# A third bank pair for the turned blocks, and earlier row factors for three blocks, in the first stage of a two-layer attention and sign-weight block

### What does this kernel compute?

```python
x = x + layernorm(attn(layernorm(x)))       # x: (8, 2048, 2048) fp32
x = x + layernorm(ffn(layernorm(x)))

def attn(x):                                 # 16 heads of 128
    q, k, v = split(x @ w_qkv, 3)            # per head: 2048 x 384
    q, k = layernorm(rope(q)), layernorm(rope(k))    # over the 128 of a head
    a = tril((q @ k.T) ** 4)
    return concat_heads((a / a.sum(-1)) @ v) @ w_out
def ffn(x):                                  # weight -> sign(w) * mean|w| of its row
    return x @ binarize(weight).T + bias
```

### What was edited?

The eight banks now give three places for a turned half block: the two halves of P0, and the upper half of P1 (PV), which the attention uses later. Half n goes to place n mod 3, still after copy n-2. ScalarE's step k copies halves 2k-5 and 2k-4, that is the second half of block k-3 and the first of block k-2, in place of both halves of block k-2. VectorE's factors of blocks 1, 2 and 3 come ahead of the statistics of the next block; those of the other blocks stay behind them.

```diff
--- before.py
+++ after.py
@@ -224,6 +224,8 @@
         PQ = [P1[:, i * 512:(i + 1) * 512] for i in range(2)]
         PV = P1[:, 1024:2048]
 
+        TURN = [P0[:, 0:1024], P0[:, 1024:2048], PV]
+
         C_ZERO, C_I128, C_I2048, C_EPS, C_TWO, C_ONE = 0, 1, 2, 3, 4, 5
 
         def cp(col):
@@ -420,9 +422,10 @@
                 if 0 <= m < MC:
                     w.wait_ge(lnc, m + 1)
                     for half in range(2):
-                        w.wait_ge(xev, 2 * (m - 1) + half + 1)
+                        n = 2 * m + half
+                        w.wait_ge(xev, n - 2)
                         for kc in range(8 * half, 8 * half + 8):
-                            mm = t.matmul(P0[:, kc * 128:(kc + 1) * 128],
+                            mm = t.matmul(TURN[n % 3][:, kc % 8 * 128:(kc % 8 + 1) * 128],
                                           LNC[:, (m % 2) * E + kc * 128:
                                               (m % 2) * E + (kc + 1) * 128],
                                           IDENT[:], start=True, stop=True)
@@ -569,13 +572,15 @@
 
 
             for k in range(MC + 4):
+                if 2 <= k <= 4:
+                    factors(k - 1)
                 if k < MC:
                     w.wait_ge(d_x[k % 5], 16 * (k // 5 + 1))
                     w.wait_ge(xag, k)
                     for nb in range(4):
                         v.bn_stats(XST[:, nb * 6:nb * 6 + 6],
                                    XIN[k % 5][:, nb * 512:(nb + 1) * 512]).then_inc(xst, 1)
-                if 2 <= k <= MC:
+                if 4 < k <= MC:
                     factors(k - 1)
                 if k < MC:
                     w.wait_ge(xst, 4 * (k + 1))
@@ -760,12 +765,10 @@
                              ACTF.Identity).then_inc(vp, 1)
 
             for k in range(MC + 4):
-                if 2 <= k < MC + 2:
-                    for half in range(2):
-                        w.wait_ge(xtr, 2 * (k - 2) + half + 1)
-                        o = (k - 2) * E + half * 1024
-                        s.activation(LNXT[:, o:o + 1024],
-                                     P0[:, half * 1024:(half + 1) * 1024],
+                for n in (2 * k - 5, 2 * k - 4):
+                    if 0 <= n < 2 * MC:
+                        w.wait_ge(xtr, n + 1)
+                        s.activation(LNXT[:, n * 1024:(n + 1) * 1024], TURN[n % 3],
                                      ACTF.Identity).then_inc(xev, 1)
                 if 1 <= k <= MC:
                     m = k - 1
```

### What does the profiler show before the change?

One profiled execution on the slowest core, in us unless ns is written; L12 is line 12 of the kernel. 1 busy time (PEld: TensorE's weight loads), 2 busy tenths in 40 slices (PEclk: granted clock), 3 DMA queues, 4 the chain that ended last, 5 costly groups with the idle time before them and its releaser, 6 DMA issues.

```text
span 1519.4 us, 31652 instructions; the slowest of 8 cores (1512.8 to 1519.4 us)
## 1 busy us (share of the span) xinstructions
PE 1408.8 (93%) x9256; PEld 809.9 (53%) x9256; DVE 1173.5 (77%) x3196; ACT 790.1 (52%) x1642; POOL 182.5 (12%) x374
## 2 busy tenths in 40 slices
PE   2779999999999999999999999867999999999996
PEld 1455566666666666566666666544444444444442
DVE  4978788888888878878888888765577777777777
ACT  3860677767767777777777777677000100101001
POOL 1000111211211111102112112212100000000000
PEclk9999999999999999999999999978999999999998
DMA  9644333623614624434335237955843243342222
GB/s 250 226 98 75 68 60 66 114 50 71 119 36 85 109 46 85 82 66 91 65 68 107 53 67 124 147 93 150 262 109 111 96 140 98 111 138 84 97 56 83
DMA packets 181734, 154.14 MB, mean 101 GB/s; under 512 B 164384, under 2 KB 164384, under 8 KB 173376
## 3 DMA queue, kind: packets, MB, share of 16 engines
q0 software_dynamic: 15840, 89.73, 24.9%
q1 hardware_dynamic: 165728, 62.40, 19.1%
HBM read 132.19 MB, written 29.36 MB: 106 GB/s over the span
## 4 chain that ended last, share of the span: by engine, by line
PE 54%; DVE 26%; issue 8%; DMA 6%; ACT 3%; SPq 1%; DVEq 1%; POOL 0%; ACTq 0%; POOLq 0%
PE P L405 22%; PE P L497 13%; PE P L511 12%; PE P L456 4%; PE P L439 4%; DVE QN L625 3%; DMA KFM<-QN 3%; DVE T L542 3%; DVE QR L552 3%; DVE QST L559 2%; DVE T L545 2%; DMA AFM<-xb 2%; DVE OUTH L656 2%; DVE XST L576 2%; DVE XB L667 1%
## 5 line engine op out<-in xcount | busy, mean ns | idle before, releaser
L405 PE MATMUL P<-WH,LNXT 128*128 128x384 bf16 x4096 | 758.3, 327 | 14.2 <-ACT VPAD L759 10.5
L405 PEld LDWEIGHTS P<-WH,LNXT 128*128 128x128 bf16 x4096 | 394.9, 98 | 276.1 <-issue 30.2
L797 ACT ACTIVATE XB<-P 128x512 bf16<-128x512 f32 (+3 forms) x640 | 330.5, 521 | 13.9 <-PE P L439 11.2
L802 ACT ACTIVATE S4B<-XB 128x512 bf16<-128x512 bf16 (+3 forms) x379 | 219.5, 579 | 54.6 <-ACT XB L797 1.7
L439 PE MATMUL P<-QFM,KFM 128*128 128x512 bf16 (+3 forms) x640 | 225.9, 358 | 7.5 <-DVE KFM L637 4.5
L511 PE MATMUL P<-SW,L2F 128*128 128x512 fp8e4 x1024 | 223.3, 379 | 0.8 <-DMA L2F<-LN2C 0.8
L497 PE MATMUL P<-LNXT,WH 128*128 128x512 bf16 x1024 | 223.3, 379 | 0.1
L511 PEld LDWEIGHTS P<-SW,L2F 128*128 128x128 bf16 x1024 | 100.0, 98 | 122.0 <-issue 1.2
L497 PEld LDWEIGHTS P<-LNXT,WH 128*128 128x128 bf16 x1024 | 100.2, 98 | 120.7 <-issue 0.2
L848 POOL TENSOR_TENSOR S4B<-S4B,TRI 128x128 bf16<-128x128 bf16 x160 | 76.3, 478 | 703.4 <-ACT S4B L802 700.7
L542 DVE TENSOR_TENSOR T<-P,CS 128x256 f32<-128x256 f32 x256 | 106.5, 416 | 60.4 <-PE P L405 59.8
(11 more groups left out here) (100 smaller groups left out, 1089.4 us busy)
## 6 DMA issues: line engine op xcount, KB each, us to landing
WH<-wqkv POOLq DMA_DIRECT2D x16, 1536.0 KB, 13.5
X<-xb POOLq DMA_DIRECT2D x9, 1024.0 KB, 5.1
out<-X POOLq DMA_DIRECT2D x9, 1024.0 KB, 4.6
XB<-fwt POOLq DMA_DIRECT2D x16, 512.0 KB, 8.0
LNXT<-wout POOLq DMA_DIRECT2D x16, 512.0 KB, 13.0
attn_sc<-AFM SPq DMA_DIRECT2D x15, 512.0 KB, 16.2
XB<-xb SPq DMA_DIRECT2D x7, 1024.0 KB, 6.9
WH<-attn_sc POOLq DMA_DIRECT2D x13, 512.0 KB, 5.9
```

Of the source, the lines that this page charges most:

```text
L405: mm = t.matmul(PQ[m % 2][:, 0:384], LNXT[:, m * E + kc * 128:m * E + (kc + 1) * 128], WH[par][:, kc * 384:(kc + 1) * 384], start=(kc == 0 ...
L797: s.activation(S2B[u % 4][:, 0:nj], PS[u % 4][:, 0:nj], ACTF.Square).then_inc(s2, 1)
L802: s.activation(S4B[u % 8][:, 0:nj], S2B[u % 4][:, 0:nj], ACTF.Square).then_inc(s4, 1)
```

### How long did it take before?

| | before |
|---|---|
| time, median of 3 runs | 1522.1 us (1521.98 to 1748.2) |
| time of the profiled execution | 1520.92 us |
| its span on the slowest core | 1519.4 us (cores 1512.8 to 1519.4) |
| PE busy | 1408.8 us (93%) |
| DVE busy | 1173.5 us (77%) |
| ACT busy | 790.1 us (52%) |
| granted TensorE clock, mean of a core | 0.983 to 0.988 |

### Faster or slower?

Run time stayed within half a per cent, down by 0.28%.

| | before | after |
|---|---|---|
| time, median of 9 runs each | 1521.98 us (1520.97 to 1748.2) | 1518.18 us (1516.66 to 1686.82) |
| ratio, after to before | | 0.9972, 95% interval 0.9962 to 0.9983 |
| time of the profiled execution | 1520.92 us | 1518.63 us |
| its span, by core | 1512.8 to 1519.4, mean 1515.9 us | 1508.4 to 1517.0, mean 1512.6 us |

The change saves 0.28% (1 less the ratio), some 4.3 us (0.0028 times 1522), with an interval of 2.6 to 5.8 us.

The account below looks back on a forecast made before the run. VectorE's 4.70 us a block was to bound the first stage and TensorE (93% busy) the stage behind it; TensorE's gapless run from about 98.5 and not 101.9 us saves 3.4 us, giving 1518.7 us, range 1516.0 to 1521.6.

Parts of the forecast that it names:

- The wait of 0.61 us goes, and VectorE sets the step at 4.70 us: First stage at pace: ScalarE's wait for TensorE gets other work in front; the step falls from 4.88 to 4.70 us.
- A third place and staggered copies together bring it: First stage: with both, a step's first copy is of a half turned a step earlier, covering ScalarE's 0.61 us wait.
- The head start of the early factors is slack and about 0.3 us of it lasts: Start of first stage: norm of block 1 moves from 28.8 to about 20 us; about 0.3 us of factors leaves VectorE.
- ScalarE would need 4.27 us a block: First stage at pace: ScalarE's own need without the 0.61 us wait, where its step is 4.88 us.
- The sum: First stage: block 4 statistics from 36.66, first rope about 39.4, eleven steps of 4.70, norm of block 15 near 95.1 us.
- the term of 3.4 us: End of first stage: TensorE works without a gap from about 98.5 us and not 101.9, lasting to the end.
- The landing stays: Start of first stage: the load of block 4 still lands at 36.66 us, and its statistics can't start before.
- TensorE stays the bound behind the stage, so the gain lasts: Stage behind the first: TensorE, 93% busy, remains the bound, so the 3.4 us should last to the end.
- The slower way, late full clock or a later landing: First stage: TensorE's full clock later or block 4 landing behind the weights costs some 5 us against 3.4 gained, 1524 us.

### Why was the prediction right, and where a step of it was not?

The main cause: in the first stage ScalarE copied each turned block right after it had been turned, and so waited 0.61 us in each of its steps of 4.88 us for TensorE; with the copies staggered over two blocks it has a half to copy that was turned before, the wait is gone, and its step falls to 4.70 us, the time that VectorE needs for a block. The order of the copies does this, not the third place: with the two old places and staggered copies the norm of block 15 came just as soon. From the statistics of block 4 to the norm of block 15 it now takes 59.15 us on every core, where it took 62.11 on average. The rest of the kernel follows from there and takes on average what it took (1415.1 us from the first unbroken run of projections to the end, as the mean of the cores, before and after), and the time fell from 1521.98 to 1518.18 us, ratio 0.9972 (0.9962 to 0.9983).

Point by point:

- *The wait of 0.61 us goes, and VectorE sets the step at 4.70 us.* Right. The copies have no wait after the change, and what ScalarE waits for is VectorE's factors of the norm, 0.44 us a step. With VectorE's statistics cut to three quarters of the columns (0.53 us less a block) the step fell by just 0.53 us and the kernel took 0.9922 of the time before.
- *A third place and staggered copies together bring it.* The prediction did not tell the two apart. Staggered copies in the two old places give the same 59.15 us to the norm of block 15; the third place with unstaggered copies leaves the wait at 0.50 us and gives 60.25 us; with neither it is 61.56 (all three with the early factors, which are worth 0.16 us beside the staggering). The gains do not add up, as VectorE's 4.70 us are the floor for both. What the third place spares is only 0.11 us a step where the copies are unstaggered, most likely one wait ahead of the turning matmuls, and 0.33 us at the end of the stage where they are staggered. The length of the distance decides this, and the average of the eight cores' spans agrees: 3.4 us less than before with staggering in two places, 2.0 with the third place unstaggered, 1.8 with neither (standard errors up to 0.6); the times of the slowest core overlap.
- *The head start of the early factors is slack and about 0.3 us of it lasts.* Right in kind: the norm of block 1 starts at 21.05 us (about 20 was forecast), 7.8 us earlier, and VectorE still waits for the load of block 4. But 0.3 was too much. Without the early factors the changed kernel is only 0.16 us longer from the statistics of block 4 to the norm of block 15: the factors of block 3 then fill the 0.17 us in which VectorE otherwise waits for those statistics to end. Alone in the old kernel they give 0.55 us; there ScalarE sets the step, and the likely reason is its earlier start.
- *ScalarE would need 4.27 us a block.* This step failed in its size: it took the step of 4.88 us less the visible wait of 0.61. The last step of the changed kernel, in which ScalarE waits for nothing, takes 4.15 us, and with shorter statistics ScalarE kept a step of 4.17. Without the wait the copies start 0.16 us behind the instruction ahead of them and not 0.88, so 0.72 us go. It changed nothing at pace, as VectorE's 4.70 is the larger.
- *The sum: from the landing at 36.66 to the norm of block 15 in 58.4 us (95.1), TensorE's run 3.4 us behind it and 3.4 us earlier than before.* The string measured 59.15 us, 0.7 longer: the first rope came 2.88 us behind the statistics' start and not 2.74 (3.06 before; the early factors took off 0.18 and not 0.3), eleven steps took 52.16 us and not 51.7 (the first took 4.77, and one has 0.33 us of idle on VectorE, which stands in the trace before the change too and has no cause shown), and the last part 4.11 and not 4.0. That last part has a wrong path and is close by luck: the prediction lets the two copies follow VectorE's last factors, but they start at 92.70 us, before these end at 93.22, and what ends last is ScalarE's own work, 4.15 us from norm to norm. The 3.43 us from there to the run are as predicted. The gain at that point was 3.3 us on average of the cores, but 0.5 of it came from loads that landed earlier in the profiled execution; by the string alone it is 2.8. So the term of 3.4 us was 0.6 too large, while the whole time fell by some 4.3 us (2.6 to 5.8). That the total of 1518.7 lay 0.5 us from the measured median is in part luck: the term was too large, and the measured gain is larger still, by some 1.5 us that the stage does not explain and that may be scatter.
- *The landing stays.* Its mean over the cores was 35.44 us before and 34.90 after, and 35.1 to 35.8 in the five variants; between the cores of one execution it differs by 2 us, so no effect of the change can be told from scatter. That it is late at all is most likely the start's traffic, blocks from SyncE's queue beside weights and tables from GpSimd's; no run took either away. The Trainium skill, DMA: Bandwidth & Descriptors, section "Issuing engines are not separate DMA queues", says that DMAs of whichever engine interleave on the same 16 engines. The trace fits that: from 5 to 30 us before the change these were full, with a mean busy share of 0.90 to 1.14 in stretches of 5 us.
- *TensorE stays the bound behind the stage, so the gain lasts.* Right on average of the cores: the output rows' first matmul starts 2.7 us earlier on average (1057.1 for 1059.8 us), the span ends 3.3 us earlier.
- *The slower way, late full clock or a later landing.* It did not come. TensorE's first projection took 4.07 us (4.86 before) and the next, from 34.04 us on, the 2.76 us that every later one of the stage takes; the granted clock is shown as 1.00 in this stretch before and after, so this trace can't put the slow first one down to it.

### What carries over to other kernels?

When an engine waits a little in each step for the engine it has just fed, look at the order of its own work first: copying what was turned a step ago removed the whole wait, and a further buffer was not needed for it (59.15 us to the norm of block 15 with two places and with three). Then look for the engine that takes over, as its time is the floor: of the 0.61 us removed only 0.18 us a step came through, because VectorE needed 4.70 us where ScalarE had taken 4.88. Where a stage hangs on one early load, compare distances from that load's landing on all cores; they told variants apart by 0.1 us where whole times scattered by several. And take an engine's own need from a step in which it waits for nothing (4.15 us here), not from a step less its visible wait (4.27).

### What did the runs show of the hardware?

- `bn_stats` of four 128x512 fp32 pieces takes 2.45 us and of four 128x384 pieces 1.92 us: 0.53 us for 4 x 128 columns, near 1.04 ns a column, and some 0.08 us for each instruction beside them (0.61 less 512 x 1.04 ns).
- One wait more ahead of a TensorE group whose other wait is the last to be met goes with 0.11 us, 2.35 for 2.24 us from the norm's start to the first turning matmul, although its count had long been reached. That it is this wait which costs it is read from the code and from six kernels that fit, three with two places (2.35) and three with three (2.24); it was not tried by itself, and the banks written differ as well.
- ScalarE's work, taken as a step less its visible wait, came out 0.12 us too long: 4.27 us for 4.15. The records of ScalarE overlap where it waits for nothing: a copy out of PSUM starts 0.16 us behind the start of an instruction whose record is 0.26 us long (92.70, 92.54). Where the copy has to wait, the idle time is counted from the end of that record, so the overlap is lost on top of it.
